# Token attention: GpSimd's gathers split around the preparation of the second batch, and the output rows read from PSUM one step sooner

## The chip, the core and the metric

One core of a Trainium2 chip runs the whole kernel. The metric is the device time of one launch in microseconds (us), smaller is better. Each time is a median over runs; the profile is one further execution. The engines are PE (TensorE), DVE (VectorE), ACT (ScalarE), POOL (GpSimd) and SP (SyncE, which here only issues DMAs).

## The reference, cut to what matters

The model is a tower of five blocks over tokens `x` of shape 16 x 256, with 256 channels. Only its first part, attention over embedded tokens, is touched:

```python
x = emb[tokens] + pos_emb[jnp.arange(s)][None, :, :]
x = layer_norm(x, ln1_g, ln1_b)
Q = (x @ Wq + bq).reshape(b, s, 16, 64).transpose(0, 2, 1, 3)   # K and V likewise
logits = jnp.einsum('bnsd,bntd->bnst', Q, K) / 8 + causal + pad_mask
attn = jnp.einsum('bnst,bntd->bnsd', softmax(logits), V)
attn_out = attn.transpose(0, 2, 1, 3).reshape(b, s, 1024) @ Wo + bo
x = x + layer_norm(attn_out, ln2_g, ln2_b)
```

After it come a GELU MLP, rotary attention, a quantised MLP, a recurrence and a ternary MLP.

## The kernel before, in words

`token_attention` treats the 16 batches of 256 tokens one after the other, and each batch in 4 steps (u = 0 to 3), a step for 4 of the 16 heads. Each engine runs its own instruction list, written by hand, and engines meet only through semaphores. Batch 0 and batch 15 are written out; batches 1 to 14 are a hardware loop of two batches a turn.

**PE**, in each step, in this order: `scores` (L316, 16 matmuls), in step 3 also the transposes of the next batch's normalised rows (`x_transposes`, L282, wait for `x1_ready` from POOL), `v_proj` (L304), `qk_proj` for the next step (L294), `out_proj` (L358), and `pv` (L347) for the step two before. In step 3 `out_proj` stands ahead of `qk_proj`. `out_proj` adds up the output rows of a batch in one PSUM bank, `t_psO`, over four steps: steps 0 to 2 of the batch after it hold its parts 1 to 3, and part 0 of a batch stands in its own step 3. So in step 2 of batch b the bank is complete for batch b-1 (`wo_done`), and in step 3 of batch b part 0 of batch b overwrites it. Before that, PE waits for `ao_read`: DVE must have read the old rows out.

**DVE**, in each step: `masked` (L414, scores from PSUM with mask and maximum), `normalise` of the step before (L428, L432), `turn_blocks` (L443, transposes of 32x32 blocks), `q_evac` (L422, the queries of the next step out of PSUM, without which PE can't begin the next `scores`). At the end of step 0 stands `prep_stats` of the next batch (L450, L455; it waits for `xe_ready` from POOL), at the end of step 1 `prep_norm` (L462). In step 3, between `masked` and `normalise`, stands `tail_stats` of the batch before: it reads the output rows from PSUM (L471, two instructions, then `ao_read`), takes their statistics (L475, L480); `tail_norm` (L486) stands at the end of step 3.

**POOL**, for each batch: `positions` (L683, adds the position rows, gives `xe_ready`), `rstd` (L635, L637), `masks` (L645, L649), `prep_affine` (L655, L659, L663, gives `x1_ready`), then `rstd` and `tail_affine` of the batch before. POOL also gathers the embedding rows: 32 indirect DMAs (`gather`, L711), one for each 128 tokens (two a batch), into the resident tensor `H`. Before the change it issues gathers 0 and 1, prepares batch 0, issues the other 30 back to back, and only then comes to `positions(1)`.

**ACT** does the exponentials (L561) and the evacuations of keys, values and contexts. **SP** moves the probabilities: four DMAs `t_st` to `t_blocks` in DRAM (L249), a wait for them, and one DMA of 1 MB back into `t_pT` (L252); `pv` waits for that one.

Of the kernel before, what the change touches and what calls it, by code (L numbers as in the profile page):

```python
# [16 lines left out]
B, T, D = 16, 256, 256  # L17
VOCAB = 8000
NT = T // P
KB = D // P  # L20
TILES = B * NT
# [13 lines left out]
def carried(eng, passed):  # L35

    eng.sem_inc(passed, 1)
# [78 lines left out]
def token_attention(nc, sem, a, H, ident, mhalf):  # L116

    with ExitStack() as ctx:
# [6 lines left out]
        index = sb("index", [P, TILES], I32)  # L125
# [59 lines left out]
        d_passed, p_passed = s_("d_passed"), s_("p_passed")  # L185
# [212 lines left out]
        def vector(dve, lead):  # L398
# [19 lines left out]
            def q_evac(u, turn, at_step):  # L418
                ps_in, done = emptied("QK%d.0" % at_step, turn)
                for i in range(2):  # L420
                    p = 2 * u + i
                    m = dve.tensor_scalar(qk[:, i, 0, :], ps_in[:, i * T:(i + 1) * T], bq[:, p:p + 1], DH ** -0.5, ALU.add, ALU.mult)  # L422
                m.then_inc(done, 1)
# [39 lines left out]
                                          ALU.subtract, ALU.mult)  # L463
                m.then_inc(xn_ready, 1)

            def tail_stats(b):

                need(dve, wo_done, b + 1)
                need(dve, res_ready, b)
                for t in range(NT):  # L470
                    m = dve.tensor_tensor(ao[:, t, :], psO[:, t * D:(t + 1) * D], bo[:, :], ALU.add)  # L471
                m.then_inc(ao_read, 1)
                dve.wait_ge(ao_read, b + 1)
                for t in range(NT):
                    m = dve.bn_stats(st2[:, t, :], ao[:, t, :])  # L475
                m.then_inc(d_tail, 1)
                dve.wait_ge(d_tail, b + 1)
                carried(dve, d_passed)
                for t in range(NT):
                    m = dve.bn_aggr(mv2[:, t, :], st2[:, t, :])  # L480
                m.then_inc(var2, 1)
# [8 lines left out]
            def batch(b, par, first, final):  # L490
                for u in range(DOUBLES):
                    last_step = u == DOUBLES - 1
                    if u == 0:
                        need(dve, mask_ready, b + 1)
                    masked(b, u, par, 0)
                    masked(b, u, par, 1)
                    if last_step and not first:
                        tail_stats(b - 1)
                    if not first or u > 0:
                        inside, v = before(b, u)  # L500
                        normalise(inside * DOUBLES + v, v % 2)
                        if not (final and last_step):
                            turn_blocks(inside, v)
                    if not last_step:
                        q_evac(u + 1, b, u)
                    elif not final:
                        q_evac(0, b, u)
                    if u == 0 and not final:
                        prep_stats(b + 1)
                    if u == 1 and not final:  # L510
                        prep_norm(b + 1)
                    if last_step and not first:
                        tail_norm(b - 1)
# [25 lines left out]
            dve.wait_ge(pn_ready, 2 * (B * DOUBLES - 1))  # L539
            normalise(B * DOUBLES - 1, 1)  # L540
            lead()
            tail_stats(B - 1)
            tail_norm(B - 1)

# [85 lines left out]
        def gpsimd(pool, lead):  # L630

            def rstd(b, var, mv, rs, seam, done):
                need(pool, var, b + 1)
                carried(pool, p_passed)
                pool.tensor_scalar(rs[:, :], mv[:, :, 1], EPS, None, ALU.add).then_inc(seam, 1)  # L635
                pool.wait_ge(seam, b + 1)
                pool.tensor_tensor(rs[:, :], rs[:, :], mhalf[:, 0:NT], ALU.pow).then_inc(done, 1)  # L637

            def masks(b, par, turn):

                need(pool, mask_ready, b)
                carried(pool, p_passed)
                need(pool, row_loaded[par], turn)
                carried(pool, p_passed)
                pool.tensor_scalar(pads[:, :], tokb[:, par, :], 0.0, NEG, ALU.is_equal, ALU.mult).then_inc(pads_ready, 1)  # L645
                need(pool, pads_ready, b + 1)
                carried(pool, p_passed)
                for t in range(NT):
                    m = pool.tensor_tensor(mask[:, par, t, :], causal[:, t, :], pads[:, :], ALU.add)  # L649
                m.then_inc(mask_ready, 1)  # L650

            def prep_affine(b):
                need(pool, xn_ready, b + 1)
                for t in range(NT):
                    m = pool.tensor_tensor(x1[:, t, :], xe[:, t, :], g1[:, :], ALU.mult)  # L655
                m.then_inc(p_prep, 1)
                pool.wait_ge(p_prep, 2 * b + 1)
                for t in range(NT):
                    m = pool.tensor_tensor(x1[:, t, :], x1[:, t, :], b1[:, :], ALU.add)  # L659
                m.then_inc(x1_ready, 1)  # L660
                pool.wait_ge(x1_ready, b + 1)
                carried(pool, p_passed)
                pool.tensor_copy(H[:, bass.ts(b, NT), :], x1[:, :, :]).then_inc(p_prep, 1)  # L663

            def tail_affine(b):
                need(pool, an_ready, b + 1)
                for t in range(NT):
                    m = pool.tensor_tensor(ao[:, t, :], ao[:, t, :], g2[:, :], ALU.mult)
                m.then_inc(p_tail, 1)
                pool.wait_ge(p_tail, 2 * b + 1)  # L670
                for t in range(NT):
                    m = pool.tensor_tensor(ao[:, t, :], ao[:, t, :], b2[:, :], ALU.add)
                m.then_inc(p_tail, 1)
                pool.wait_ge(p_tail, 2 * b + 2)
                need(pool, p_prep, 2 * b + 2)
                pool.tensor_tensor(H[:, bass.ts(b, NT), :], H[:, bass.ts(b, NT), :], ao[:, :, :], ALU.add
                                   ).then_inc(res_ready, 1)

            def positions(b):

                need(pool, xn_ready, b)
                carried(pool, p_passed)
                pool.tensor_tensor(xe[:, :, :], H[:, bass.ts(b, NT), :], pos[:, :, :], ALU.add).then_inc(xe_ready, 1)  # L683

            def batch(b, par, first, final):
                if not final:
                    if first:
                        pool.wait_ge(gathered1, 16 * NT)
                    positions(b + 1)
                    rstd(b + 1, var1, mv1, rs1, seam1, rstd1)  # L690
                    masks(b + 1, 1 - par, (b + 1) * 8 + (16 if par else 8))
                    prep_affine(b + 1)
                if not first:
                    rstd(b - 1, var2, mv2, rs2, seam2, rstd2)
                    tail_affine(b - 1)
                else:
                    pool.wait_ge(gathered, 16 * (TILES - 2 * NT))

            pool.memset(ident[:, :], 0.0)
            pool.memset(causal[:, :, :], 0.0).then_inc(c_chain, 1)  # L700
            pool.wait_ge(c_chain, 1)
            pool.affine_select(out=ident[:, :], in_=ident[:, :], compare_op=ALU.not_equal, fill=1.0, base=0,
                               pattern=[[-1, P]], channel_multiplier=1)

            pool.affine_select(out=causal[:, :, :], in_=causal[:, :, :], compare_op=ALU.is_ge, fill=NEG, base=0,
                               pattern=[[P, NT], [-1, T]], channel_multiplier=1).then_inc(consts, 1)
            pool.wait_ge(consts, 2)
            pool.wait_ge(indexed, 1)

            def gather(t, done):  # L710
                pool.indirect_dma_start(out=H[:, t, :], out_offset=None, in_=a["emb"],  # L711
                                        in_offset=bass.IndirectOffsetOnAxis(ap=index[:, t:t + 1], axis=0)
                                        ).then_inc(done, 16)

            for t in range(NT):
                gather(t, gathered0)
            pool.wait_ge(first_loaded, FIRST_LOADED)
            rstd(0, var1, mv1, rs1, seam1, rstd1)
            prep_affine(0)
            for t in range(NT, 2 * NT):  # L720
                gather(t, gathered1)
            for t in range(2 * NT, TILES):
                gather(t, gathered)
            batches(pool, batch)
            lead()
            rstd(B - 1, var2, mv2, rs2, seam2, rstd2)
            tail_affine(B - 1)
# [2126 lines left out]
```

## Time and profile before

| | us |
|---|---|
| median of 3 runs | 1855.66 |
| lowest and highest | 1853.55, 1856.18 |
| the profiled execution's own time | 1855.42 |
| its span in the trace | 1853.6 |
| PE busy in the span | 1677.3 (90%) |
| DVE busy | 1367.5 (74%) |
| ACT busy | 1145.6 (62%) |
| POOL busy | 568.5 (31%) |

Token attention takes the span from its start to about 792 us. In the page's strip of 40 slices, PE is at 9 or more tenths busy in nearly all slices except the first two (4 and 5 tenths). A timeline row gives start, duration, engine, line, operation and tiles, then in brackets the idle time of the engine ahead of it and who ended it. `t_x` is the normalised input rows of a batch, `t_xe` the same before the affine part, `t_ao` the output rows, `t_ring` one of seven shared PSUM banks.

### The profile page before, as it was taken

To read this page: it belongs to the slowest core of one execution; us is meant where nothing else is said; L and a number is where in the kernel's file an instruction comes from. 1 tells how busy PE (TensorE), PEld (TensorE's weight loads), DVE (VectorE), ACT (ScalarE), POOL (GpSimd) and SP (SyncE) were. 2 spreads that over 40 slices of the span, in tenths; PEclk is the share of its full clock that TensorE was granted. 3 is DMA by queue.
4 is the path that set the end of the run, shared out by engine and by line. 5 is a ranking of instruction groups with operands and counts; after the bars stand their busy time and mean duration, and the time that the engine had idled before them with its cause. 6 is when DMAs were issued, how large, how long until landed. Compare 5 with 4: busy or idle time off the path is not lost. (4 is left out here: it accounts for less than half of the span.)

```text
span 1853.6 us, 35163 instructions
## 1 busy us (share of the span) xinstructions
PE 1677.3 (90%) x10658; PEld 1220.3 (66%) x10658; DVE 1367.5 (74%) x4454; ACT 1145.6 (62%) x3232; POOL 568.5 (31%) x866
## 2 busy tenths in 40 slices
PE   4599999999999999999999799999997767999887
PEld 3477777777777777766666467777675335887444
DVE  2688888888888887634324488888886889998786
ACT  1455555555555555522222388888997877886897
POOL 6322232222222222120000333333332413443454
PEclk9799999999999999999999899999999888999999
DMA  8667666666666666450000000000000000000011
GB/s 178 146 208 211 184 185 187 187 188 189 190 188 184 185 184 188 130 192 0 1 1 1 1 2 0 0 0 0 0 0 1 1 1 1 1 1 1 18 35 41
DMA packets 63871, 158.00 MB, mean 85 GB/s; under 512 B 8208, under 2 KB 21008, under 8 KB 55568
## 3 DMA queue, kind: packets, MB, share of 16 engines
q1 hardware_dynamic: 62224, 152.57, 27.7%
q0 software_dynamic: 1536, 4.20, 1.6%
q8 instruction: 40, 0.66, 0.1%
q14 instruction: 71, 0.58, 0.1%
HBM read 87.53 MB, written 69.21 MB: 85 GB/s over the span
## 5 line engine op out<-in xcount | busy, mean ns | idle before, releaser
L561 ACT ACTIVATE t_pr<-t_sm,t_nmx 128x256 f32<-128x256 f32 x512 | 253.3, 496 | 107.8 <-DVE t_nmx L414 107.8
L414 DVE CUSTOM_DVE_ANT_0 t_sm<-t_ring,t_mask 128x256 f32<-128x256 f32 x512 | 181.6, 421 | 128.2 <-PE t_ring L316 112.1
L294 PE MATMUL t_ring<-t_xT,t_wqk 128*128 128x256 f32 x1024 | 233.4, 381 | 0.8 <-ACT t_xT L578 0.8
L294 PEld LDWEIGHTS t_ring<-t_xT,t_wqk 128*128 128x128 f32 x1024 | 195.8, 191 | 27.7 <-ACT t_xT L578 1.1
L432 DVE TENSOR_SCALAR t_pr<-t_pr,t_rsu 128x256 f32<-128x256 f32 x512 | 156.6, 379 | 0.0
L570 ACT ACTIVATE t_at<-t_ring,t_bv 128x256 f32<-128x256 f32 x128 | 53.7, 471 | 163.3 <-PE t_ring L347 163.3
L316 PE MATMUL t_ring<-t_qk 64*128 64x256 f32 x1024 | 129.6, 393 | 27.3 <-DVE t_qk L422 25.2
L994 ACT ACTIVATE m_hid<-m_psH,m_bias 128x512 f32<-128x512 f32 x64 | 44.0, 688 | 175.5 <-PE m_psH L915 175.5
L443 DVE STREAM_TRANSPOSE t_st<-t_pr 128x1024 f32<-128x1024 f32 x124 | 146.7, 1221 | 0.0
L1742 ACT ACTIVATE r_pr<-r_sm,r_nmx 128x256 f32<-128x256 f32 x256 | 130.4, 509 | 14.6 <-DVE r_nmx L1616 14.6
L316 PEld LDWEIGHTS t_ring<-t_qk 64*128 64x128 f32 x1024 | 95.0, 189 | 60.5 <-issue 26.3
L347 PE MATMUL t_ring<-t_pT,t_vs 128*64 128x256 f32 x1024 | 124.6, 385 | 10.6 <-DMA t_pT<-t_blocks 8.9
L358 PE MATMUL t_psO<-t_wo,t_at 128*128 128x256 f32 x512 | 123.5, 384 | 10.2 <-DVE t_ao L471 9.2
L304 PE MATMUL t_ring<-t_wv,t_xT 128*128 128x256 f32 x512 | 126.7, 390 | 0.0
L1614 DVE CUSTOM_DVE_ANT_0 r_sm<-r_psS,kr_mask 128x256 f32<-128x256 f32 x256 | 106.6, 416 | 24.2 <-PE r_psS L1462 20.9
L915 PE MATMUL m_psH<-m_xT,m_w 128*128 128x512 f32 x256 | 121.2, 596 | 3.4 <-ACT m_xT L986 3.4
L925 PE MATMUL m_psO<-m_w,m_hid 128*128 128x256 f32 x512 | 121.2, 380 | 0.0
L925 PEld LDWEIGHTS m_psO<-m_w,m_hid 128*128 128x128 f32 x512 | 96.2, 190 | 37.7 <-issue 23.4
L635 POOL TENSOR_SCALAR t_rs<-t_mv 128x2 f32<-128x2 f32 x32 | 8.1, 254 | 367.7 <-DVE t_mv L480 253.3
L358 PEld LDWEIGHTS t_psO<-t_wo,t_at 128*128 128x128 f32 x512 | 96.8, 192 | 28.6 <-issue 14.4
L304 PEld LDWEIGHTS t_ring<-t_wv,t_xT 128*128 128x128 f32 x512 | 95.4, 196 | 24.2 <-issue 16.6
L347 PEld LDWEIGHTS t_ring<-t_pT,t_vs 128*64 128x64 f32 x1024 | 69.3, 136 | 60.1 <-issue 33.6
(315 smaller groups left out, 3935.6 us busy)
## 6 DMA issues: line engine op xcount, KB each, us to landing
t_blocks<-t_st SPq DMA_DIRECT2D x248, 256.0 KB, 4.1
t_pT<-t_blocks SPq DMA_DIRECT2D x62, 1024.0 KB, 4.8
out_dram<-b_res SPq DMA_DIRECT2D x16, 256.0 KB, 2.1
t_tokb<-in_tok_x_dram SPq DMA_DIRECT2D x16, 128.0 KB, 4.8
m_w<-in_mlp_W_dram SPq DMA_DIRECT2D x2, 1024.0 KB, 8.0
m_braw<-in_ter_w_dram SPq DMA_DIRECT2D x2, 1024.0 KB, 12.1
t_wqk<-in_tok_Wq_dram SPq DMA_DIRECT2D x4, 256.0 KB, 4.2
t_wqk<-in_tok_Wk_dram SPq DMA_DIRECT2D x4, 256.0 KB, 4.8
```

The lines of the kernel that those rows point to most:

```text
L294: m = pe.matmul(out[:, i * T:(i + 1) * T], wqk[:, u, j, k, i * P:(i + 1) * P], xT[:, k, :], start=(k == 0), stop=(k == KB - 1))
L304: m = pe.matmul(out[:, t * 2 * P:(t + 1) * 2 * P], xT[:, k, :].rearrange("p (m t) -> p t m", t=NT)[:, t], wv[:, u, k, :], start=(k == 0), ...
L316: m = pe.matmul(outs[h][0][:, t * T:(t + 1) * T], qk[h * DH:(h + 1) * DH, i, 0, t * P:(t + 1) * P], qk[h * DH:(h + 1) * DH, i, 1, :], star ...
L347: m = pe.matmul(out[h * DH:(h + 1) * DH, i * T:(i + 1) * T], vs[:, u, k, c:c + DH], pT[:, u % 2, :, k, c:c + DH].rearrange("p g (t a) -> p ...
L358: m = pe.matmul(psO[:, t * D:(t + 1) * D], at[:, i, t * P:(t + 1) * P], wo[:, 2 * u + i, :], start=(u == 0 and i == 0 and t == 0), stop=(u ...
L414: m = dve.tensor_tensor_reduce(sm[:, i, j, :], ps_in[:, t * T:(t + 1) * T], mask[:, par, t, :], -1.0, UNSET, ALU.add, ALU.min, nmx[:, i, j ...
L432: m = dve.tensor_scalar(pr[:, par, i, j, :], pr[:, par, i, j, :], rsu[:, i, j:j + 1], None, ALU.mult)
L443: dve.transpose(st[:, par, :, :, i * P:(i + 1) * P].rearrange("p j k (h a) -> p h j k a", a=32), pr[:, par, i, :, :].rearrange("p h (j b k ...
L561: m = nc.scalar.activation(pr[:, par, i, j, :], sm[:, i, j, :], ACT.Exp, bias=nmx[:, i, j:j + 1], scale=-1.0, accum_out=su[:, par, i, j:j ...
L915: m = pe.matmul(psH[:, j % 2, :], w1[:, kb, j * P:(j + 1) * P], xT[:, kb, :], start=(kb == 0), stop=(kb == KB - 1))
L925: m = pe.matmul(psO[:, t, :], hid[:, j % 2, t * P:(t + 1) * P], w2[:, j, :], start=(j == 0 and t % 2 == 0), stop=(j == FB - 1), skip_group ...
L1742: nc.scalar.activation(pr[:, par, h, 0:T], sm[:, par, h, 0:T], ACT.Exp, bias=nmx[:, par, h, 1:2], scale=-1.0, accum_out=su[:, 1, blk, h, f ...
```

## The change

Two edits, both of order alone.

1. `gather` is issued in four parts: gathers 0 to 3 at once at the start (0 and 1 were there before; 2 and 3 now ahead of `rstd(0)` and `prep_affine(0)`); gathers 4 to 15 in batch 0, between `masks(1)` and `prep_affine(1)`; gathers 16 to 31 behind `prep_affine(1)`, ahead of the wait for all of them.
2. The two reads of `t_psO` and their signal `ao_read` leave `tail_stats` (DVE, step 3, behind `masked`) and become `tail_read`, which stands at the end of step 2, behind `q_evac`. The statistics stay in step 3. After the last batch both stand together.

```diff
-            def tail_stats(b):
+            def tail_read(b):
                 need(dve, wo_done, b + 1)
                 need(dve, res_ready, b)
                 for t in range(NT):
                     m = dve.tensor_tensor(ao[:, t, :], psO[:, t * D:(t + 1) * D], bo[:, :], ALU.add)
                 m.then_inc(ao_read, 1)
+
+            def tail_stats(b):
+
                 dve.wait_ge(ao_read, b + 1)
+                carried(dve, d_passed)
                 for t in range(NT):
                     m = dve.bn_stats(st2[:, t, :], ao[:, t, :])
...
+                    if u == 2 and not first:
+                        tail_read(b - 1)
...
             lead()
+            tail_read(B - 1)
             tail_stats(B - 1)
...
                     masks(b + 1, 1 - par, (b + 1) * 8 + (16 if par else 8))
+                    if first:
+                        for t in range(2 * NT, TILES // 2):
+                            gather(t, gathered)
                     prep_affine(b + 1)
                 if not first:
                     rstd(b - 1, var2, mv2, rs2, seam2, rstd2)
                     tail_affine(b - 1)
                 else:
+                    for t in range(TILES // 2, TILES):
+                        gather(t, gathered)
                     pool.wait_ge(gathered, 16 * (TILES - 2 * NT))
...
             for t in range(NT):
                 gather(t, gathered0)
+            for t in range(NT, 2 * NT):
+                gather(t, gathered1)
             pool.wait_ge(first_loaded, FIRST_LOADED)
             rstd(0, var1, mv1, rs1, seam1, rstd1)
             prep_affine(0)
-            for t in range(NT, 2 * NT):
-                gather(t, gathered1)
-            for t in range(2 * NT, TILES):
-                gather(t, gathered)
             batches(pool, batch)
```

On POOL, from the first gathers to the end of batch 0, the order before is this (`t_xe<-H,t_pos` is `positions(1)`, the second `t_x<-t_xe,t_g` is `prep_affine(1)`):

```order
L711 DMA H<-in_tok_emb_dram,t_index 128x256 x2
L635 TENSOR_SCALAR t_rs<-t_mv 128x2
L637 TENSOR_TENSOR t_rs<-t_rs,k_mhalf 128x2
L655 TENSOR_TENSOR t_x<-t_xe,t_g 128x256 x2
L659 TENSOR_TENSOR t_x<-t_x,t_b 128x256 x2
L663 COPY H<-t_x 128x512
L711 DMA H<-in_tok_emb_dram,t_index 128x256 x30
L683 TENSOR_TENSOR t_xe<-H,t_pos 128x512
```

and with the change, from `prep_affine(0)` on (the gathers ahead of it are now four):

```order
L662 TENSOR_TENSOR t_x<-t_xe,t_g 128x256 x2
L666 TENSOR_TENSOR t_x<-t_x,t_b 128x256 x2
L670 COPY H<-t_x 128x512
L690 TENSOR_TENSOR t_xe<-H,t_pos 128x512
L642 TENSOR_SCALAR t_rs<-t_mv 128x2
L644 TENSOR_TENSOR t_rs<-t_rs,k_mhalf 128x2
L652 TENSOR_SCALAR t_pads<-t_tokb 128x256
L656 TENSOR_TENSOR t_mask<-t_causal,t_pads 128x256 x2
L693 DMA H<-in_tok_emb_dram,t_index 128x256 x12
L662 TENSOR_TENSOR t_x<-t_xe,t_g 128x256 x2
L666 TENSOR_TENSOR t_x<-t_x,t_b 128x256 x2
L670 COPY H<-t_x 128x512
```

Behind the last of these stand the other 16 gathers. `positions(1)` now has no gather between it and `prep_affine(0)`; 12 gathers stand ahead of `prep_affine(1)`.

On DVE, at the end of step 2 of batch 1 in the loop, the order before is

```order
L432 TENSOR_SCALAR t_pr<-t_pr,t_rsu 128x256 x8
L443 STREAM_TRANSPOSE t_st<-t_pr 128x4x8x32 x2
L32 REGISTER_ALU
L422 TENSOR_SCALAR t_qk<-t_ring,t_bq 128x256 x2
L32 ISA
```

and with the change

```order
L432 TENSOR_SCALAR t_pr<-t_pr,t_rsu 128x256 x8
L443 STREAM_TRANSPOSE t_st<-t_pr 128x4x8x32 x2
L32 REGISTER_ALU
L422 TENSOR_SCALAR t_qk<-t_ring,t_bq 128x256 x2
L471 TENSOR_TENSOR t_ao<-t_psO,t_bo 128x256 x2
L32 ISA
```

The two reads now stand behind the queries of step 3, ahead of step 3's `masked`.

## Rows read from the trace of the kernel before

**Rows 1.** The page: busy time by engine
```profile
PE 1677.3 (90%) x10658; PEld 1220.3 (66%) x10658; DVE 1367.5 (74%) x4454; ACT 1145.6 (62%) x3232; POOL 568.5 (31%) x866
```
**Rows 2.** Waits: who waited for whom, us in total, times, longest
```profile
DVE t_st L450 <- POOL t_xe L683: 24.5, 1, 24.5
```
**Rows 3.** Timeline of POOL and DVE, 0 to 60 us
```profile
17.57 1.09 POOL L711 DMA_INDIRECT H<-in_tok_emb_dram,t_index  x1 [0.17 <-issue]
...
54.00 0.95 POOL L711 DMA_INDIRECT H<-in_tok_emb_dram,t_index  x1 [0.30 <-issue]
...
56.27 0.75 DVE L450 BATCH_NORM_STATS2 t_st<-t_xe 128x6 f32<-128x256 f32 x2 [24.46 <-POOL t_xe L683]
...
57.41 0.42 DVE L414 CUSTOM_DVE_ANT_0 t_sm<-t_ring,t_mask 128x256 f32<-128x256 f32 x1
```
**Rows 4.** Timeline of POOL and PE, 0 to 70 us
```profile
11.81 0.24 POOL L635 TENSOR_SCALAR t_rs<-t_mv 128x2 f32<-128x2 f32 x1 [4.60 <-issue]
...
33.59 2.00 PE L316 MATMUL t_ring<-t_qk 64*128 64x256 f32 x16 [0.98 <-issue]
...
59.93 1.46 POOL L649 TENSOR_TENSOR t_mask<-t_causal,t_pads 128x256 f32<-128x256 f32 x2 [0.18 <-POOL t_pads L645]
...
66.20 3.78 PE L316 MATMUL t_ring<-t_qk 64*128 64x256 f32 x16 [25.23 <-DVE t_qk L422]
...
66.87 1.41 POOL L655 TENSOR_TENSOR t_x<-t_xe,t_g 128x256 f32<-128x256 f32 x2 [5.48 <-DVE t_xe L462]
...
69.93 0.61 POOL L663 COPY H<-t_x 128x512 f32<-128x512 f32 x1 [0.17 <-POOL t_x L659]
```
**Rows 5.** Line L711, the gathers: from issue to landing
```profile
DMA to landing us min/median/max: 3.4/6.4/6.8
```
**Rows 6.** Timeline: PE's transposes of batch 1, DVE in step 0 of batch 1
```profile
80.23 0.66 PE L282 MATMUL t_ring<-k_ident,t_x 128*128 128x128 f32 x4
...
99.05 0.74 DVE L450 BATCH_NORM_STATS2 t_st<-t_xe 128x6 f32<-128x256 f32 x2
...
101.85 0.42 DVE L414 CUSTOM_DVE_ANT_0 t_sm<-t_ring,t_mask 128x256 f32<-128x256 f32 x1 [1.66 <-PE t_ring L316]
```
**Rows 7.** DMA issues of 64 to 90 us, then of 16 to 24 us: KB each, us to landing
```profile
t_pT<-t_blocks SPq DMA_DIRECT2D x2, 1024.0 KB, 4.9
...
t_wo<-in_tok_Wo_dram SPq DMA_DIRECT2D x1, 1024.0 KB, 7.1
```
**Rows 8.** Line L358, PE's output projection: what it sat idle for (us, times)
```profile
  DVE t_ao L471: 9.2, 14
```
**Rows 9.** Timeline of one batch in the loop, steps 2 and 3
```profile
352.02 2.00 PE L316 MATMUL t_ring<-t_qk 64*128 64x256 f32 x16
...
353.35 0.43 DVE L414 CUSTOM_DVE_ANT_0 t_sm<-t_ring,t_mask 128x256 f32<-128x256 f32 x1 [2.71 <-PE t_ring L316]
...
355.82 0.34 SPq L252 DMA_DIRECT2D t_pT<-t_blocks  x1
...
356.11 0.75 DVE L471 TENSOR_TENSOR t_ao<-t_psO,t_bo 128x256 f32<-128x256 f32 x2
...
357.00 1.96 PE L358 MATMUL t_psO<-t_wo,t_at 128*128 128x256 f32 x8 [0.66 <-DVE t_ao L471]
...
362.35 1.95 PE L347 MATMUL t_ring<-t_pT,t_vs 128*64 128x256 f32 x16
```
**Rows 10.** Timeline of PE in the last batch
```profile
770.68 3.69 PE L331 MATMUL t_ring<-k_ident,t_pr 128*128 128x128 f32 x16 [3.37 <-DVE t_pr L432]
```
**Rows 11.** DVE's normalise without and with POOL beside it; POOL's L668
```profile
358.14 2.19 DVE L432 TENSOR_SCALAR t_pr<-t_pr,t_rsu 128x256 f32<-128x256 f32 x8
...
368.52 3.17 DVE L432 TENSOR_SCALAR t_pr<-t_pr,t_rsu 128x256 f32<-128x256 f32 x8
...
368.43 1.27 POOL L683 TENSOR_TENSOR t_xe<-H,t_pos 128x512 f32<-128x512 f32 x1
...
L668 POOL TENSOR_TENSOR t_ao<-t_ao,t_g x32: 722/727/774, 134.6 to 797.4; 128x256 f32<-128x256 f32 x32
```

More of the change, by code:

```diff
@@ L683, in positions, with gather @@
                 pool.tensor_tensor(xe[:, :, :], H[:, bass.ts(b, NT), :], pos[:, :, :], ALU.add).then_inc(xe_ready, 1)
+            def gather(t, done):
+                pool.indirect_dma_start(out=H[:, t, :], out_offset=None, in_=a["emb"],
+                                        in_offset=bass.IndirectOffsetOnAxis(ap=index[:, t:t + 1], axis=0)
+                                        ).then_inc(done, 16)
             def batch(b, par, first, final):
@@ L708, in gpsimd @@
             pool.wait_ge(indexed, 1)
[L710 to L713, printed above, removed]
             for t in range(NT):
                 gather(t, gathered0)
+            for t in range(NT, 2 * NT):
+                gather(t, gathered1)
             pool.wait_ge(first_loaded, FIRST_LOADED)
```

## The prediction

> **What bounds the kernel now.** I read the page first: PE is busy 90% of the span [rows 1], so what PE waits for is what can be won. The list of waits then holds one item out of scale: DVE's `prep_stats(1)` waits once, 24.5 us, for POOL's `positions(1)` [rows 2]. PE has a wait of the same size, 25.23 us for DVE's queries ahead of the scores of step 2 [rows 4]. They are one stall. The timeline shows it: POOL issues gathers from 17.57 to 54.95, one every 1.25 us (0.95 busy, 0.30 idle), and only then `positions(1)` (1.27 us, as in [rows 11]); DVE's statistics start at 56.27 after 24.46 idle [rows 3]. DVE had finished its queries at 31.81, so `positions(1)` was late by its whole place in the list. Otherwise PE loses little; the largest item that comes back each batch and is not a DMA is `out_proj` waiting for `t_ao`: 14 times, 9.2 us [rows 8].
>
> **Edit 1, the gathers.** Removed: the 30 gathers between `prep_affine(0)` and `positions(1)`. POOL ends its copy at 17.40 (the first gather behind it starts at 17.57 after 0.17 idle [rows 3]), `positions(1)` takes 1.27, so `t_xe` stands at 18.7, long before DVE wants it at 31.8. Its rows, gather 3, are issued near 8.75: four gathers end 2.1 us ahead of POOL's next work, which has 4.60 idle before it at 11.81 [rows 4], room for two steps of 1.25, and land by 15.6 even at 6.8 us [rows 5]. So the two gathers at the start are free on POOL; they share DMA with the first weights, for which I allow 0 to 0.5 us and take 0.
>
> DVE: `prep_stats(1)` runs from 31.8 to 32.9. `masked` of step 1 needs PE's scores, which began at 33.59 [rows 4]; in a later step it follows their start by 1.3 us (353.35 after 352.02 [rows 9]), so 34.86 instead of 57.41 [rows 3]. The whole chain behind moves forward by **22.55**: scores of step 2 from 66.20 to 43.65. PE's slow start there (3.78 us for 16 matmuls instead of 2.00 [rows 4]) also goes, but I give it nothing: `pv` in that step waits for the probabilities anyway.
>
> Next, what is late instead. POOL after DVE's statistics needs 4.0 us to the end of `masks(1)` (57.41, where the statistics end [rows 3], to 61.39 [rows 4]), so 36.9. Then 12 gathers: the first step 1.09 + 0.30, then 1.25 each, ending at 52.0. `prep_affine(1)` takes 2.9 us to `t_x` and 3.7 with the copy (66.87 to 69.76, 0.17 ahead of the copy, and 70.54 [rows 4]): 54.9 and 55.7. PE wants `t_x` for the transposes at 80.23 [rows 6] less 22.55, 57.7. In time by 2.8.
>
> Then 16 gathers: from 55.8, the last issued at 74.7 and landed 6.4 later [rows 5], 81.1; `positions(2)` ends at 82.4. Here is the new wait: DVE wants it in step 0 of batch 1, at 99.05 [rows 6] less 22.55, 76.5. **The statistics of batch 2 wait 5.9 us.** Statistics take 1.1, so `masked` of step 1 begins at 83.6, where it stood at 101.85: what is left of the 22.55 is 18.25. DVE had 1.66 idle there, which is counted in this.
>
> Two costs the trace of before does not show. First, gathers beside DVE's `normalise`. Where a POOL elementwise operation lay beside it, `normalise` took 3.17 instead of 2.19, and the POOL operation at most 774 ns instead of 722, 7% [rows 11]. No gather lay beside one. Bounds: nothing, or POOL standing still for all of the four `normalise` that fall into the gathers, 4 x 2.19 = 8.8. I take the nearest POOL row, 7% of 0.95 us on 28 gathers, **1.9**. Second, DMA: 28 gathers now share the DMA engines with the moves of the probabilities. A transfer of 1 MB lands in 4.9 us there and took 7.1 in the stretch with weights and gathers [rows 7]; so 0 to 2.2 each on 4 moves, and since `pv` is two steps behind its scores, a late move delays the steps after it only every second time: 0 to 4.4 in all, and with `normalise` 1 us longer twice, 0 to 6.4. But PE and DVE are 22.55 - 18.25 = 4.3 us early against the wait for `positions(2)`, so most of this lies inside that wait; I take 0 and keep 2.1 as the bound.
> Edit 1: 18.25 - 1.9 = **16.35 us**.
>
> **Edit 2, the reads.** The two reads take 0.75 us and end at 356.86; PE sat idle 0.66 us and started at 357.00 [rows 9]. At their new place DVE is done with the queries at 350.64 (2.71 idle ahead of 353.35). PE's last output projection ended near 350.1, since a `pv` of 1.95 lies between it and the scores at 352.02, so `wo_done` is there, and 0.75 fits into the 2.71 [rows 9]. Nothing is queued behind the reads that PE needs sooner. `res_ready`, which frees `t_ao`, came in step 0. PE: 14 x 0.66 = **9.2 us**. In the last batch PE's wait is for `normalise` (3.37 us [rows 10]), behind the reads in DVE's list, and shrinks by their **0.75**. Does a DMA take the gap? `pv` of step 3 began at 362.35, its data was issued at 355.82 [rows 9] and needs about 4.8, so 360.6: 1.7 us spare, 0.66 needed. The later moves follow DVE, which is 0.75 earlier too. Other bound: 0, rival D. Together 9.95.
>
> **Sum.** 16.35 + 9.95 = 26.3. All parts behind token attention only start sooner. The profiled execution's own time was 1855.42, 0.24 under the median; against the median: 1855.66 - 26.3 = **1829.4**.
>
> **The rule that speaks against it.** The trace shows an exclusion between DVE and POOL: one of the eight instructions of `normalise` stood still until `positions` ended (3.17 against 2.19 [rows 11]). The Trainium skill, page "SBUF — State Buffer", section "Who interferes with whom" and the box on DVE blocking DMA ahead of it, says that GpSimd writes the descriptors of its own DMAs through the port pair it shares with VectorE and can't while a two-port VectorE operation such as an SBUF to SBUF tensor_scalar holds it; it gives 620 ns alone and 3100 ns beside a copy. No gather in this trace lies beside such an operation. An estimate by that ratio, with every gather beside such an operation, would be some 4.7 us a gather; with the four `normalise` alone it is rival A's time, not 1829.4.
>
> **Rivals.**
> *A, gathers stand still under `normalise`.* For it: the exclusion just read. Against: POOL's own operations lost 7% at most. Price: POOL 8.8 later, edit 1 is 18.25 - 8.8 = 9.45, time 1836.3. The page's rule, taken for these four places alone, is this rival.
> *B, gathers hold `normalise` up.* If each of its eight instructions waits for one gather, it takes 8 x 1.25 = 10 us, 7.8 more, and 28 gathers meet 3.5 of them: 27.3 us against 22.55. With edit 2: 1855.66 - 9.95 + 4.75 = 1850.5.
> *C, no wait for `positions(2)`.* If the last gather lands in 3.4 us instead of 6.4 [rows 5] and POOL loses nothing: 18.25 + 3.0 + 9.95 = 31.2, 1824.5. Against: landing was 6.4 whenever gathers ran back to back.
> *D, edit 2 gives nothing*, since a DMA or ACT takes the gap: 1855.66 - 16.35 = 1839.3. Against: the 1.7 us spare.
> *E, slower.* If gathers get no time at all while DVE works, they run only while DVE waits for them: 12 x 1.25 and 2.9 ahead of the transposes, 16 x 1.25, 6.4 and 1.3 ahead of `positions(2)`, 45.6 us exposed. With 22.55 removed and 9.95 from edit 2 that is 1855.66 + 13.1 = 1868.8. It decides from 32.5 of the 45.6 exposed. Against: the 29 steps from the gather at 17.57 to that at 54.00 [rows 3] took 1.39 and then 1.25 each, also those before 31.81, where DVE was at work on `masked` and queries.
> That the change doesn't do what it says: the orders show that it does.
>
> **How the numbers follow.** Forecast 0.57, A 0.22, B 0.05, C 0.08, D 0.05, E 0.03. The forecast's own range is 1827.5 (POOL loses nothing) to 1831.5 (2.1 of DMA and `normalise` beyond the wait). The range 1823 to 1839.5 takes in A, C and D and leaves out B and E, 0.08, and the edges of the rest. A measurement can tell about 0.2% (3.7 us) from no change. E is the 0.03 of slower. The others add up to 0.97 on the faster side; B lies nearest to no change, and a B somewhat worse than worked out is the same, so 0.02 of it goes there: faster 0.95, same 0.02, slower 0.03.
>
> **What would show it.** Right: `prep_stats(1)` without idle time; PE's scores of step 2 near 43.7; the last gather near 75 to 77; one wait of DVE's L450 for `positions(2)` of 4 to 8 us; the L358 wait for `t_ao` gone from the list. Wrong: gathers well above 1.25 us apart during `normalise` (A); `normalise` of 4 us or more (B); the L347 wait for `t_pT` grown by several us over the loop (D); PE's transposes L282 waiting for `t_x` (towards E).

## The result and the profile after

The changed kernel takes 1841.38 us (median of 5 runs, 1835.51 to 1843.61) against 1855.66 before (5 runs, 1853.55 to 1857.41): ratio 0.9920, 95% interval 0.9899 to 0.9941, 14.3 us less. Forecast were 26.3 us less and a range from 1823 to 1839.5; the time lies above it. The direction was right, the size was not.

The profiled execution has a span of 1841.7, 11.9 less than before; it took 1843.61 us, the slowest of the five, so what is read off it shows a little less of the gain than the median does. Its list of waits, PE's part up to 780 us (us in total, times, longest):

```profile
PE t_ring L347 <- DMA t_pT<-t_blocks: 18.6, 26, 7.4
...
PE t_ring L347 <- issue: 9.7, 4, 7.4
...
PE t_ring L316 <- DVE t_qk L422: 2.3, 1, 2.3
```

The wait of 25.2 us for DVE's queries is down to 2.3, and the 14 waits for `t_ao` [rows 8] are gone. In their place PE waits for the probabilities that SP moves (`t_pT`): 18.6 and 9.7 us where it was 8.9 and 1.2.

The timeline of PE over batch 0 and step 0 and 1 of batch 1 shows where:

```profile
34.88 2.00 PE L316 MATMUL t_ring<-t_qk 64*128 64x256 f32 x16 [0.98 <-issue]
...
44.56 3.61 PE L316 MATMUL t_ring<-t_qk 64*128 64x256 f32 x16 [2.30 <-DVE t_qk L422]
...
60.94 3.68 PE L347 MATMUL t_ring<-t_pT,t_vs 128*64 128x256 f32 x16 [7.36 <-issue]
64.55 2.33 PE L316 MATMUL t_ring<-t_qk 64*128 64x256 f32 x16
...
76.01 1.95 PE L347 MATMUL t_ring<-t_pT,t_vs 128*64 128x256 f32 x16 [1.63 <-issue]
...
94.38 3.68 PE L347 MATMUL t_ring<-t_pT,t_vs 128*64 128x256 f32 x16 [7.38 <-DMA t_pT<-t_blocks]
97.99 2.67 PE L316 MATMUL t_ring<-t_qk 64*128 64x256 f32 x16
...
109.58 2.00 PE L316 MATMUL t_ring<-t_qk 64*128 64x256 f32 x16
```

The scores of step 2 come at 44.56 instead of 66.20 [rows 4], 21.6 earlier. Those of step 2 of batch 1 come at 109.58. In the kernel before they came at 111.45:

```profile
111.45 2.00 PE L316 MATMUL t_ring<-t_qk 64*128 64x256 f32 x16
```

Of 21.6 us, 1.9 are left 65 us later. SP's own rows in that stretch are the other half of the picture:

```profile
43.78 2.86 SPq L249 DMA_DIRECT2D t_blocks<-t_st  x4
51.69 0.34 SPq L252 DMA_DIRECT2D t_pT<-t_blocks  x1
...
54.85 2.34 SPq L249 DMA_DIRECT2D t_blocks<-t_st  x4
65.19 0.34 SPq L252 DMA_DIRECT2D t_pT<-t_blocks  x1
73.79 5.02 SPq L249 DMA_DIRECT2D t_blocks<-t_st  x4
87.80 0.34 SPq L252 DMA_DIRECT2D t_pT<-t_blocks  x1
```

From the first write of a move to PE's start on its data: 17.2, 21.2 and 20.6 us. Before, the first move went out at 65.42 and PE started on it at 76.43, 11.0 us. POOL and DVE:

```profile
52.21 0.95 POOL L693 DMA_INDIRECT H<-in_tok_emb_dram,t_index  x1 [0.30 <-issue]
...
75.89 0.95 POOL L693 DMA_INDIRECT H<-in_tok_emb_dram,t_index  x1 [0.30 <-issue]
87.00 1.26 POOL L690 TENSOR_TENSOR t_xe<-H,t_pos 128x512 f32<-128x512 f32 x1 [10.16 <-DMA H<-in_tok_emb_dram,t_index]
```

```profile
88.29 0.75 DVE L450 BATCH_NORM_STATS2 t_st<-t_xe 128x6 f32<-128x256 f32 x2 [0.88 <-POOL t_xe L690]
```

POOL kept its beat of 1.25 us and issued its last gather at 75.89 (forecast 75 to 77), but `positions(2)` could start on it only 11.1 us later, where 6.4 to the landing were taken. DVE's wait for `positions(2)` was 0.88 us, where 5.9 were forecast: DVE itself was late by then (its queries were done at 87.40, where 76.5 was forecast).

### The profile page after: what moved, and what is told of

It reads as the page before. It is cut to its first block and busy times, and to the rows that moved or that the text cites. A ratio compares the mean times of both kernels' runs of the same rounds, so it can differ in the third digit from the quotient of the medians.

```text
span 1841.7 us, 35160 instructions
## 1 busy us (share of the span) xinstructions
PE 1674.0 (91%) x10639; PEld 1222.4 (66%) x10658; DVE 1368.6 (74%) x4454; ACT 1145.6 (62%) x3232; POOL 568.9 (31%) x866
## 5 line engine op out<-in xcount | busy, mean ns | idle before, releaser
L347 PE MATMUL t_ring<-t_pT,t_vs 128*64 128x256 f32 x1024 | 128.1, 393 | 28.4 <-DMA t_pT<-t_blocks 18.6
L347 PEld LDWEIGHTS t_ring<-t_pT,t_vs 128*64 128x64 f32 x1024 | 70.9, 139 | 79.2 <-issue 53.6
L358 PE MATMUL t_psO<-t_wo,t_at 128*128 128x256 f32 x512 | 121.4, 380 | 0.9 <-ACT t_at L577 0.9
L358 PEld LDWEIGHTS t_psO<-t_wo,t_at 128*128 128x128 f32 x512 | 97.2, 191 | 14.5 <-ACT t_at L577 1.6
```

Source lines behind the costliest of these rows:

```text
L347: m = pe.matmul(out[h * DH:(h + 1) * DH, i * T:(i + 1) * T], vs[:, u, k, c:c + DH], pT[:, u % 2, :, k, c:c + DH].rearrange("p g (t a) -> p ...
L358: m = pe.matmul(psO[:, t * D:(t + 1) * D], at[:, i, t * P:(t + 1) * P], wo[:, 2 * u + i, :], start=(u == 0 and i == 0 and t == 0), stop=(u ...
```

## The experiments

Each kernel was timed in 5 rounds beside the kernel before. Theory T, formed on the rows above: the gathers and the moves of the probabilities slow each other down in the DMA engines; `pv` waits for the moves, and most of what the early `positions(1)` gives is lost there. The rivals: the edits disturb each other; the wait for the last gather ahead of `positions(2)` is the bound (the prediction's own step); gathers cost POOL's or DVE's time, wherever they lie.

**Edit 1 alone.** The tail is as before, the gathers as in the change.

```diff
-                    if u == 2 and not first:
-                        tail_read(b - 1)
```

> Edit 1 alone (gathers in four parts; the output rows read in step 3 as before). Theory T: the gathers share the DMA engines with the moves of the probabilities, so that most of the 22.6 us that the early positions(1) gives back is lost in PE's waits for t_pT; edit 1 alone then gives what the whole change gave (14.3) less the 9.95 of edit 2, about 4 us: 1851 us, 1847 to 1854, with two waits of PE's L347 for t_pT of about 7 us and one of 1 to 2 in batches 0 and 1. Rival R (the two edits disturb each other): edit 1 alone gives its predicted 16, near 1839.

Measured: 1852.09 us (11 runs, 1847.78 to 1854.77), 4.0 less than the 1856.09 before beside it, ratio 0.9977 (0.9968 to 0.9986). Its waits of L347 in the first 100 us are 7.61, 2.11 and 6.23. The loss belongs to edit 1 and needs nothing of edit 2.

**Edit 2 alone.** The gathers are as before, `tail_read` as in the change.

> Edit 2 alone (output rows read at the end of step 2; gathers as before). Both the prediction's step and theory T: the 14 waits of 0.66 us go and the last batch's wait for normalise shrinks by 0.75, together 9.95: 1845.7 us, 1844 to 1847; DVE's stall of 24.5 us for positions(1) stays. Rival (a DMA takes the gap): nothing, 1855.7, with the L347 waits for t_pT grown by 9 us.

Measured: 1845.66 us (1842.54 to 1846.20), ratio 0.9939 (0.9925 to 0.9952), 10.4 less than the 1856.09 before beside it. The step of the prediction, 9.95, holds (the interval is 8.9 to 13.9 us). The last batch's wait fell from 3.4 to 2.6 us. The two edits add up: 4.0 + 10.4 = 14.4 against 14.3 for both.

**The wait for the last gather taken out.** `positions(2)` waits for gathers 4 to 15 only.

```diff
+                    elif par == 0:
+                        pool.wait_ge(gathered2, 16 * (TILES // 2))
...
                     for t in range(TILES // 2, TILES):
-                        gather(t, gathered)
-                    pool.wait_ge(gathered, 16 * (TILES - 2 * NT))
+                        gather(t, gathered2)
+                    pool.wait_ge(gathered, 16 * (TILES // 2 - 2 * NT))
```

> The changed kernel, but positions(2) and all behind it in batch 1 wait only for gathers 4 to 15; gathers 16 to 31 are waited for ahead of positions(3). All gathers stay at their place and beside the same moves. Theory T: DVE's wait for positions(2) was 0.88 us and PE's late t_pT lies behind it anyway, so 1841 within the scatter of the changed kernel (1835 to 1844), the L347 waits stay at 7, 2 and about 5 to 7 us. The prediction's mechanism (positions(2) waits for the last gather and that is the bound): 4 to 6 us less, 1835 to 1837.

Measured: 1839.98 us (1836.29 to 1842.44, ratio 0.9910, 0.9896 to 0.9923), inside the scatter of the changed kernel. By the time alone the 4 us of the rival can't be excluded; the trace decides. `positions(2)` now runs at 75.95, DVE never waits for it, and PE waits all the same, 8.97 and 8.33 us (two waits, where three were expected):

```profile
60.06 3.66 PE L347 MATMUL t_ring<-t_pT,t_vs 128*64 128x256 f32 x16 [8.97 <-issue]
92.61 3.68 PE L347 MATMUL t_ring<-t_pT,t_vs 128*64 128x256 f32 x16 [8.33 <-DMA t_pT<-t_blocks]
```

With this the mechanism on which the forecast's 18.25 rested falls.

**Twelve gathers moved into POOL's idle stretch.** In the changed kernel POOL sits idle for 15.08 us behind `positions(1)`, and no move has begun.

```diff
                     positions(b + 1)
+                    if first:
+                        for t in range(2 * NT, TILES // 2):
+                            gather(t, gathered)
                     rstd(b + 1, var1, mv1, rs1, seam1, rstd1)
                     masks(b + 1, 1 - par, (b + 1) * 8 + (16 if par else 8))
-                    if first:
-                        for t in range(2 * NT, TILES // 2):
-                            gather(t, gathered)
```

> The changed kernel, with gathers 4 to 15 moved forward to right behind positions(1), where POOL is idle for 15 us and no move of probabilities has begun; the other 16 stay behind prep_affine(1), which now can start at about 45 instead of 53. Theory T: the first move (from 43.8 us) is met by no gather until about 49, PE's wait for t_pT in step 2 falls from 7.4 to 0 to 3 us, and gathers are over by 70 instead of 77; of the some 17 us lost 7 come back: 1834 us, 1829 to 1838. If what costs is the number of gathers and not what they lie beside (POOL's time or the port it shares with DVE): no gain, 1841.

Measured: 1835.80 us (4 runs, 1832.64 to 1837.19), ratio 0.9890 (0.9875 to 0.9905), 5.6 below the changed kernel; the two intervals still overlap a little. As many gathers, another place. The wait in step 2 fell from 7.36 to 3.90, not to the 0 to 3 expected; one of 7.90 came in step 3 of batch 0, since the other 16 now lay on the second move (first write 52.08, read issued 64.91).

**Eight gathers added in mid-loop.** This prices gathers beside moves by themselves, on the kernel of edit 2 alone. Work is added, none left out.

```diff
+                if isinstance(b, int) and b == 3:
+                    for j in range(8):
+                        pool.indirect_dma_start(out=extra[:, 0 + j, :], out_offset=None, in_=a["emb"],
+                                                in_offset=bass.IndirectOffsetOnAxis(ap=index[:, j:j + 1], axis=0)
+                                                ).then_inc(extra_done, 16)
```

> The kernel of edit 2 alone with 8 gathers added in batch 3, back to back behind prep_affine(4), into a tile that nothing reads; GpSimd is idle there. Its stall for positions(1) and all else stay. Theory T (gathers slow the moves of the probabilities down, and PE waits for them): the changed kernel lost some 20 us over 28 such gathers, so 8 cost 4 to 7 us over edit 2 alone (1845.7): 1850 to 1853, as one or two waits of PE's L347 for t_pT of 3 to 7 us in batch 3 or 4. If gathers cost nothing beside the moves: 1845.7.

Measured: 1849.37 us (6 runs, 1847.53 to 1851.52), ratio 0.9965 (0.9953 to 0.9977) against 0.9939 (0.9925 to 0.9952) for edit 2 alone: 3.7 above it, a little under the expected 4 to 7. In the profile the gathers run from 204.75 to 214.6; the move that began at 211.04 had its read issued at 221.50, 10.5 us later instead of 5.9, and PE waited:

```profile
205.39 0.34 SPq L253 DMA_DIRECT2D t_pT<-t_blocks  x1
...
211.04 2.89 SPq L250 DMA_DIRECT2D t_blocks<-t_st  x4
221.50 0.34 SPq L253 DMA_DIRECT2D t_pT<-t_blocks  x1
```

```profile
226.94 3.37 PE L348 MATMUL t_ring<-t_pT,t_vs 128*64 128x256 f32 x16 [4.24 <-DMA t_pT<-t_blocks]
```

**The same eight, two a batch.**

> The same 8 extra gathers as two each in batches 1 to 4, at the same place of each batch. If a gather takes the same from PE wherever it lies (T with a fixed price): the same 4 to 7 us as the bunch of eight. If only a bunch longer than the idle part of the DMA engines in a step (about a third of 11 us) hurts: 0 to 2 us, 1846 to 1848.

Measured: 1844.45 us (1843.89 to 1846.59), ratio 0.9942 (0.9928 to 0.9955), no dearer than edit 2 alone (1845.66) and 4.9 below the eight in a row. This pair of runs is the cleanest comparison: in both, POOL's batches 1 to 4 are written out instead of looped, and only the places of the eight gathers differ. The price is one of bunching, not of the number. That a pair fits into the pause of the moves and eight in a row don't is the likely reason, worked out further below.

**Gathers spread, four and two at a time.** Gathers 4 to 15 go behind `positions(1)`, 16 to 19 ahead of `prep_affine(1)`; the last twelve go four each into batches 0, 1 and 2, or two each into batches 1 to 6. POOL's first batches are written out for it. The piece that differs:

```diff
-                if isinstance(b, int) and b in (0, 1, 2):
-                    for t in range(TILES // 2 + 4 + 4 * b, TILES // 2 + 8 + 4 * b):
+                if isinstance(b, int) and 1 <= b <= 6:
+                    for t in range(TILES // 2 + 2 + 2 * b, TILES // 2 + 4 + 2 * b):
                         gather(t, gathered2)
```

> The changed kernel with gathers 4 to 15 right behind positions(1), 16 to 19 ahead of prep_affine(1), and the last twelve four each in batches 0, 1 and 2, waited for at the end of batch 2. Theory T: only the four of batch 0 meet the first moves, four each in batches 1 and 2 may cost 1 to 2 us; nearly all of the 22.6 us stays: 1826 us, 1822 to 1830. If the place beside the moves did not matter: 1836 as with twelve moved.

> As the run with four each, but the last twelve gathers two each in batches 1 to 6, none in batch 0 behind prep_affine(1). Theory T: the first moves meet no gather after 44 us, pairs cost 0 to 0.5 us each: 1823 to 1826 us, 1 to 3 below the run with four each. If pairs cost as much as fours: the same time.

Measured: 1826.09 us for fours (1825.30 to 1826.44, ratio 0.9837, 0.9824 to 0.9850) and 1824.34 for pairs (1824.22 to 1829.85, ratio 0.9838, 0.9824 to 0.9851). They are 30 and 31 us below the kernel before and 15 and 17 below the change; between them the intervals tell no difference. PE's timeline with pairs, 36 to 112 us, all rows with idle time:

```profile
43.50 2.00 PE L316 MATMUL t_ring<-t_qk 64*128 64x256 f32 x16 [2.45 <-DVE t_qk L422]
...
53.88 1.95 PE L347 MATMUL t_ring<-t_pT,t_vs 128*64 128x256 f32 x16 [2.99 <-issue]
...
98.68 1.95 PE L347 MATMUL t_ring<-t_pT,t_vs 128*64 128x256 f32 x16 [0.67 <-DMA t_pT<-t_blocks]
...
110.21 1.95 PE L347 MATMUL t_ring<-t_pT,t_vs 128*64 128x256 f32 x16 [0.15 <-issue]
```

The waits of 7 us are gone, and no matmul group takes 3.68 us. The scores of step 2 of batch 1 begin at

```profile
88.90 2.00 PE L316 MATMUL t_ring<-t_qk 64*128 64x256 f32 x16
```

which is 22.55 us before the 111.45 of the kernel before: with the gathers out of the way of the moves, the whole 22.55 of the prediction is there, and nothing of it is lost to a wait for `positions(2)`. The 2.99 us that PE still waits in step 2 lie beside no slow move; they stand where the slow start of the scores (3.78 us instead of 2.00) was before, for which the prediction gave nothing, rightly.

## Why the prediction was wrong

**The stall and its cause: right.** `prep_stats(1)` ran at 33.01 without idle time, and the scores of step 2 began at 44.56, 0.9 behind the 43.65 worked out. In this execution the start was slower than the 0 to 0.5 allowed: `t_xe` of batch 0 began at 10.37 instead of 9.74, PE's first projections took 6.18 us instead of 5.53, and the scores of step 1 came 1.29 us later (34.88 after 33.59). That gathers 2 and 3 did it is not shown. The same scores began between 33.67 and 35.04 in the six profiled kernels with four gathers at the start, and between 33.31 and 34.85 in the four with two.

**The step that failed: "0 to 2.2 each on 4 moves ... most of this lies inside that wait; I take 0".** The cost of gathers beside moves was mis-sized, and with it the sum. PE's share of it is read off the timeline above: 7.36 - 0.97 (its wait before) in step 2, 1.63 in step 3, 7.38 in step 0 of batch 1, together 15.4; two `pv` of 3.68 instead of 1.95 and two groups of scores of 2.33 and 2.67 instead of 2.00 add 4.5; the start adds the 0.9 by which step 2 was late. Together 20.8, against 20.7 that are missing between 22.55 and 1.87.

Two faults in the reading led there. First, I took the bound from one transfer, the 1 MB read (4.9 against 7.1 us), and left out the four writes ahead of it. Under gathers the writes took 7.9, 10.3 and 14.0 us from the first issue to the read's issue, where 6.0 were normal. Second, the row that would have warned was in the trace of before and I did not use it: what gathers take of the DMA engines when nothing else runs, 44 to 54 us (packets, MB, share of 16 engines), beside the moves' own share in one batch, 340 to 392 us:

```profile
q0 software_dynamic: 376, 1.03, 82.3%
```

```profile
q1 hardware_dynamic: 3549, 9.58, 65.0%
```

82 and 65 are 147%: both at once can't keep their pace. In numbers: 8 gathers were issued in those 10 us, so one takes 10 x 0.823 / 8 = 1.03 us of all 16 engines; a move takes 0.65 of a step of 10.9, 7.1 us, and leaves 3.8 us of pause. Two gathers (2.1 us) fit into that, eight (8.2 us) don't. From 43.8 to 94.4 the changed kernel ran some 24 gathers and three moves: 24.7 + 21.3 = 46 us of work in 50.6, an estimate; by the profile the mean share there is 0.87, 44 us. During the second move, from 54.85 to 65.20, it is 0.99: the engines were full, and both sides were late. Fullness does not account for all of the third move. From 73.8 to 88 the mean share is 0.71, and from 84 to 88 only 0.22, while its last write had not landed; what held that write, when most of the 16 engines were idle, is open. In the changed kernel, from 44 to 52 us, the two queues have these shares:

```profile
q0 software_dynamic: 219, 0.62, 48.4%
q1 hardware_dynamic: 576, 1.05, 44.6%
```

I had let a window of the start reassure me, where weights and gathers ran at over 350 GB/s. There only 0.30 MB of the 2.95 were gathered rows, so it said nothing of gathers at full rate.

**The wait for `positions(2)`: wrong as a bound.** Splitting its semaphore changed nothing that can be told. It could not bind, because PE and DVE had lost their lead to the moves by then. Rival C had this wait nearly right (0.88 us instead of none), but for another reason: the last gather landed later than taken, not sooner.

**Gathers beside `normalise`: 1.9 us taken, hardly any measured.** Twelve gathers took 14.9 us (38.22 to 53.16), as if alone, with two `normalise` among them; those took 2.34 and 2.62 instead of 2.19. A third, beside the other 16 gathers, took 2.33, and the fourth of the four forecast lay behind them. Rivals A, B and E fall. Rival A's time (1836.3) is nearer to the result than the forecast's, but for another reason.

**Edit 2: right**, 10.4 us against 9.95, and rival D falls. The 1.7 us spare at `pv` of step 3 was there: after the change `pv` in step 3 has no idle time before it in the batches looked at (at 129.93, 176.38, 356.26). The sign named for D, a grown wait for `t_pT`, is there only in small: from 200 to 780 us PE's L347 waits for 8.9 us in all instead of 7.4.

## What to carry to other kernels

When work on one queue is moved under other work, add up the shares of the DMA engines of both in the windows where each runs alone; above 100% (147% here) the move trades a good part of a stall for a slower stretch. Keep such transfers in the pauses: two gathers a batch cost nothing here, eight in a row cost 3.7 us, 28 in two bunches cost 18.6 of a 22.6 us gain. And look for the idle stretch of the issuing engine that lies ahead of the traffic: 15 us of it stood unused.

## What the runs showed of the hardware

- A gather of 128 rows of 1 KB took about 1.03 us of all 16 DMA engines at some 103 GB/s in total (8 gathers, 10 us, share 82%), while streams with weights in them reached 350 to 390 GB/s. Why gathered rows move so slowly, and how the engines divide themselves between the two queues, was not tried.
- The gathers' work on POOL did not suffer from VectorE here. The gather at 39.62 lay fully beside `normalise` (39.12 to 41.46) and took 0.95 us; over the changed kernel's 32 gathers the median is 947 ns, 946 before. What the Trainium skill, page "SBUF — State Buffer", section "A bandwidth-pool intuition that's wrong (but worth ruling out)", reports of a GpSimd DMA (620 ns alone, 3100 ns beside a VectorE `tensor_copy`, since its descriptors can't be written meanwhile) did not show beside instructions of 0.27 us. The `normalise` beside gathers lost 0.1 to 0.4 us each (eight such instructions), far from the 1 us that an elementwise GpSimd operation costs it [rows 11].
- PE's granted clock was 0.50 (1.2 GHz) from 60 to 64 us and again from 92 to 96, each time behind a wait of 7.4 us, and 16 matmuls took 3.68 us instead of 1.95: 1.7 us more on each wait of 7.4. It also fell behind a wait of only 2.30 us, at 44.56 (16 matmuls in 3.61 instead of 2.00):

```profile
44.00:48.00 4.00, 3.44 (x16) 2.42 (x16) 2.52 (x11) 0.49 (x2) 3.08 (x4) 0.60 0.89 243
60.00:64.00 4.00, 3.06 (x16) 1.91 (x16) 0.00 (x0) 0.00 (x0) 3.09 (x4) 0.50 1.13 313
92.00:96.00 4.00, 1.62 (x8) 1.03 (x10) 0.00 (x0) 0.00 (x0) 1.35 (x2) 0.50 0.85 303
```

  These rows give the window, then the busy time of PE, its weight loads, DVE, ACT and POOL, the granted clock (0.60, 0.50, 0.50), the DMA share and GB/s. In the version with pairs the same scores waited 2.45 us and then took 2.00 at a clock of 1.00, so the length of the wait alone does not tell when the clock falls.
- The kernels with the long DMA waits scatter more than some others: the changed kernel's five runs span 8.1 us, the eleven of edit 1 alone 7.0, the version with fours 1.1. But the version with pairs, which has no such wait, spans 5.6, so that the waits make the scatter is not shown.
